# Pair scores on one core: TensorE's transposes as column-tiled matmuls, gates of two quads at a time, exponentials last

## The chip, the cores and the metric

The kernel runs on one core of one Trainium2 chip. The metric is the device time of one execution in microseconds (us). Before the change three runs took 777.18, 778.07 and 781.13 us, so the median is 778.07 us.

## The reference

There are 512 groups of 48 persons. Every person has a row of 256 numbers in a table (and one first-order number). For each group all 1,128 pairs of its members are formed, and each pair gets a score from a small network:

```python
v = person_embed[group]
iu, ju = np.triu_indices(G, k=1)
e = v[:, iu, :] * v[:, ju, :]
h = sigmoid(einsum('bpd,dh->bph', e, W1) + b1)
a = sigmoid(einsum('bph,ho->bpo', h, W2) + b2)[..., 0]
a_hat = softmax(a, axis=1)
second = einsum('bpd,bp,d->b', e, a_hat, p)
return sigmoid(first + second) * 2.0 - 1.0
```

W1 is 256 x 30, W2 is 30 x 1, all in float32. `first` is the sum of the members' first-order numbers.

## The kernel before

The work is done in 128 quads of four groups each (`QB` = 4). Sixteen blocks of eight quads share their head weights, and four quads make a step whose gates leave together. The persons of two quads (8 x 48 = 384 rows, an "oct") fill three tiles of 128 gathered rows.

For each quad, in this order:

- GpSimd gathers the members' rows from the table with indirect DMAs (`gather`, L308 to L322): two tiles behind the products of an odd quad, one behind those of an even quad. Once per block it also gathers the head rows of a later block (`gather_heads`, L324), and in every other block a second tile of them (`gather_rest`, L331).
- TensorE turns the gathered rows, so that the 256 features lie on the partitions: `transpose_quad` (L526 to L539) issues four transposes per quad into the PSUM tile `members`, for each half of the features one of 128 rows and one of 64 rows. `transpose_heads` (L541) does the same for head rows, one transpose in half of the quads.
- ScalarE copies `members` to SBUF as `ringed` (`ring_quad`, L679), with 20 columns repeated behind the end, so that "row k" of pairs is the members times the members shifted by k.
- VectorE and GpSimd multiply the pairs. The 42 ringed members give 20 whole rows and a half row per group. VectorE (`products`, L458) makes the first 11 rows in one instruction (L463), then the half row (L466), then rows up to `rows_dve(quad)` (L469). GpSimd (`multiply`, L338) makes the rest of the 20. How many rows VectorE makes is written out by hand in `ROWS_DVE` (L76), one number for each quad of a block, and in `ROWS_DVE_LAST` for the last four quads. `pairs` has two buffers: the products of a quad wait for the scores of the quad two before.
- TensorE makes the scores (`make_scores`, L548): 8 matmuls for each half (bank) of the pairs, with 431 columns, each in one of four column tiles of 32, a column tile for each of the four groups. Row 0 of a tile's 32 outputs is the pair sum weighted by p, rows 1 to 30 are the hidden units.
- The pairs that have one of the first six members go another way: ScalarE scales W1 by these head rows (`scale_weights`, L691), 62 small operations per block, and TensorE makes their scores straight from `ringed` (`make_member_scores`, L556), 48 matmuls of 42 to 47 columns in column tiles.
- ScalarE takes the tanh of both (L738, L740) into `hidden` (two buffers); SP writes the pair sums to HBM (L282).
- TensorE makes the gates (`make_gates`, L570): 12 matmuls per quad in pieces of 94 columns (`QUARTER`), again in four column tiles, with three passes that accumulate in one PSUM tile `gates_of` of 376 columns. After four quads ScalarE takes their tanh (L750) and SP writes the gates to HBM, 12 DMAs per step (L291 to L296).

TensorE's order is written out in L613 to L646. In the turn of quad q it makes the first bank's scores of q, the gates of q-1 (`gates_behind`, L585, which waits for `s_hidden`), waits for VectorE's products, transposes quad q+2, waits for GpSimd's products, makes the second bank's scores and the member scores, and in some quads a head transpose.

At the end gates and sums are fetched back (L265 early, at quad 120; L279 late, in the last quads), ScalarE takes exponentials (`weigh`, L702), VectorE pools (L492, L514) and the result leaves. The last four quads' gates and sums stay on the chip. In the last quad ScalarE's order (L722 to L734) is: tanh of the first bank, tanh of the member scores, exponentials of the late rows (which wait for `s_late`), tanh of the second bank. The last gates need that last tanh.

## Time and profile before

| | |
|---|---|
| median of three runs | 778.07 us |
| the profiled execution, its own time | 778.72 us |
| its span, first to last instruction | 777.0 us |
| TensorE matmuls busy | 748.9 us, 19976 instructions |
| TensorE weight loads busy | 428.5 us |
| VectorE busy | 747.8 us |
| ScalarE busy | 683.9 us |
| GpSimd busy | 673.0 us |
| granted TensorE clock, mean | 0.995 |

Busy times of one engine don't count twice where instructions overlap. Matmuls are pipelined and their ends are modelled, so the starts of TensorE's instructions say more than their durations. In a row of the timeline stand the start, the time until the last of the merged instructions ends, engine, line, operation, the tiles written and read, the shapes, the count, and in brackets the idle time of that engine just before, with what ended it.

### The profile page before, as it was taken

Reading aid. Unit: us, or ns where it says so; the run is one execution under the profiler, and the core shown is the slowest. Engines: PE = TensorE matmul, PEld = TensorE weight load, DVE = VectorE, ACT = ScalarE, POOL = GpSimd, SP = SyncE. Lnnn points to the kernel's source line nnn. Section 1 sums busy time; section 2 is a strip of 40 time slices with the busy share of each in tenths; the row PEclk is TensorE's granted clock in tenths of the full one; section 3 lists DMA queues with packets and bytes.
Section 4 is the critical chain, followed back from the end, with each engine's and each line's share of the span. In section 5 each row is a group of like instructions: output and inputs, shape, how many; then the busy total and the mean of one; then the engine's idle time right before and its main releaser. Section 6 shows DMA issues by size and latency. Waiting matters only on the chain.

```text
span 777.0 us, 43869 instructions
## 1 busy us (share of the span) xinstructions
PE 748.9 (96%) x19976; PEld 428.5 (55%) x19976; DVE 747.8 (96%) x441; ACT 683.9 (88%) x1675; POOL 673.0 (87%) x362
## 2 busy tenths in 40 slices
PE   4899999999999999999999999999999999999997
PEld 1454555555555555555556555555555555555553
DVE  6998999999999999999999999999999999999997
ACT  3999999898989899999999999899998999999644
POOL 7988898988888888998889898898888989889875
PEclk9999999999999999999999999999999999999998
DMA  4232323323232322423223332332223223232622
GB/s 54 49 49 39 54 45 50 51 43 48 45 59 42 50 46 39 62 46 47 47 43 54 48 52 48 47 50 45 49 44 54 48 43 53 41 50 48 181 61 60
DMA packets 25593, 40.55 MB, mean 52 GB/s; under 512 B 16764, under 2 KB 17008, under 8 KB 25408
## 3 DMA queue, kind: packets, MB, share of 16 engines
q0 software_dynamic: 10368, 28.55, 24.7%
q1 hardware_dynamic: 13592, 9.19, 4.3%
q8 instruction: 157, 2.57, 1.4%
q14 instruction: 28, 0.23, 0.1%
q10 hardware_dynamic: 1448, 0.01, 0.1%
HBM read 33.17 MB, written 4.48 MB: 48 GB/s over the span
## 4 chain that ended last, share of the span: by engine, by line
PE 87%; ACT 8%; DMA 2%; issue 2%; SPq 1%; POOL 0%; DVE 0%; DVEq 0%; ACTq 0%
PE score L551 47%; PE by_member L563 17%; PE members L537 14%; PE gates_of L575 8%; ACT scaled L698 5%; PE by_member L544 2%; ACT hidden L738 1%; DMA scaled<-sum_rows 1%; SPq L295 1%; DMA heads_rows<-in_table_dram,heads_idx 1%; ACT hidden L740 0%; ACT ringed L688 0%; DMA raw_soon<-in_r_group_dram 0%; POOL gathered L312 0%; DMA gate_rows<-gates 0%
## 5 line engine op out<-in xcount | busy, mean ns | idle before, releaser
L463 DVE TENSOR_TENSOR pairs<-members,ringed 128x3696 f32<-128x3696 f32 x128 | 512.3, 4002 | 17.6 <-ACT ringed L689 8.1
L343 POOL TENSOR_TENSOR pairs<-ringed 128x1680 f32<-128x1680 f32 (+2 forms) x128 | 453.8, 3546 | 46.7 <-PE score L551 36.1
L551 PE MATMUL score<-pairs,weights 128*32 128x431 f32 x4096 | 428.8, 533 | 1.4 <-issue 1.2
L698 ACT ACTIVATE scaled<-heads,weights 128x192 f32<-128x192 f32 (+1 forms) x992 | 418.4, 617 | 0.0
L312 POOL DMA_INDIRECT gathered<-in_table_dram,person_idx x186 | 180.5, 970 | 37.8 <-issue 30.9
L469 DVE TENSOR_TENSOR pairs<-members,ringed 128x1344 f32<-128x1344 f32 (+2 forms) x128 | 202.1, 1579 | 0.0
L563 PEld LDWEIGHTS by_member<-ringed,scaled 128*32 128x32 f32 x12288 | 158.4, 110 | 73.7 <-issue 62.7
L551 PEld LDWEIGHTS score<-pairs,weights 128*32 128x32 f32 x4096 | 114.8, 109 | 133.1 <-issue 117.7
L563 PE MATMUL by_member<-ringed,scaled 128*32 128x47 f32 (+4 forms) x12288 | 164.8, 205 | 6.5 <-ACT scaled L698 3.1
L738 ACT ACTIVATE hidden<-score,bias 128x862 f32<-128x862 f32 x127 | 125.5, 988 | 32.6 <-PE score L551 27.7
L537 PE MATMUL members<-ident,gathered 128*128 128x128 f32 (+1 forms) x512 | 128.4, 302 | 5.7 <-DMA gathered<-in_table_dram,soon_idx 3.8
L575 PEld LDWEIGHTS gates_of<-hidden,gate_w 128*32 128x32 f32 x2976 | 77.7, 109 | 53.9 <-issue 46.6
L537 PEld LDWEIGHTS members<-ident,gathered 128*128 128x128 f32 (+1 forms) x512 | 70.5, 138 | 66.1 <-issue 7.4
L575 PE MATMUL gates_of<-hidden,gate_w 128*32 128x94 f32 x2976 | 87.4, 244 | 0.5 <-issue 0.5
L740 ACT ACTIVATE hidden<-by_member,bias 128x267 f32<-128x267 f32 x127 | 61.7, 486 | 27.6 <-PE by_member L563 13.8
L688 ACT COPY ringed<-members 128x384 f32<-128x384 f32 x128 | 66.3, 518 | 8.8 <-PE members L537 8.8
L466 DVE TENSOR_TENSOR pairs<-members,ringed 128x168 f32<-128x168 f32 x128 | 41.2, 322 | 0.0
L689 ACT COPY ringed<-members 128x160 f32<-128x160 f32 x128 | 37.7, 295 | 0.0
L544 PE MATMUL by_member<-ident,heads_rows 128*128 128x128 f32 x64 | 19.4, 307 | 1.9 <-DMA heads_rows<-in_table_dram,heads_idx 1.9
L683 ACT COPY firsts_table<-gathered 128x6 f32<-128x6 f32 x64 | 14.6, 229 | 6.2 <-PE members L537 6.2
L326 POOL DMA_INDIRECT heads_rows<-in_table_dram,heads_idx x16 | 15.6, 978 | 4.9 <-issue 4.3
L750 ACT ACTIVATE gates<-gates_of,bias 128x376 f32<-128x376 f32 x31 | 17.9, 577 | 0.0
(88 smaller groups left out, 88.6 us busy)
## 6 DMA issues: line engine op xcount, KB each, us to landing
gate_rows<-gates SPq DMA_DIRECT2D x372, 5.9 KB
gathered<-in_table_dram,person_idx POOLq DMA_INDIRECT x186, 3.8
sum_rows<-hidden SPq DMA_DIRECT2D x124, 17.6 KB
scaled<-gate_rows SPq DMA_DIRECT2D x1, 1692.0 KB, 9.4
scaled<-sum_rows SPq DMA_DIRECT2D x1, 1692.0 KB, 13.8
scaled<-gate_rows SPq DMA_DIRECT2D x1, 493.5 KB, 4.2
scaled<-sum_rows SPq DMA_DIRECT2D x1, 493.5 KB, 6.1
heads_rows<-in_table_dram,heads_idx POOLq DMA_INDIRECT x24, 4.2
```

Of the source, the lines that this page charges most:

```text
L312: nc.gpsimd.indirect_dma_start(gathered[:, o % 2, j, :], None, table[:, :], bass.IndirectOffsetOnAxis(ap=idx, axis=0)).then_inc(done[o % 2 ...
L343: nc.gpsimd.tensor_tensor(rows_of(quad, k0, ROWS + 1 - k0), repeated(ringed[:, quad % STEP, :, XH:G], ROWS + 1 - k0), ring_from(quad, k0, ...
L463: nc.vector.tensor_tensor(rows_of(quad, 1, ROWS_FIRST), repeated(here[:, :, XH:G], ROWS_FIRST), ring_from(quad, 1, ROWS_FIRST), ALU.mult). ...
L469: nc.vector.tensor_tensor(rows_of(quad, k0, nk), repeated(here[:, :, XH:G], nk), ring_from(quad, k0, nk), ALU.mult).then_inc(s_edve, 1)
L537: last = nc.tensor.transpose(members[:, quad % 2, c * QB * G + col:c * QB * G + col + p1 - p0], gathered[p0:p1, slot, j, c * P:(c + 1) * P ...
L551: last = nc.tensor.matmul(score[CT * t:CT * (t + 1), quad % 2, s, 0:BANK], weights[:, c, :], pairs[:, quad % 2, c, t, s * BANK:(s + 1) * B ...
L563: last = nc.tensor.matmul(by_member[CT * t:CT * (t + 1), col:col + G - 1 - a], scaled_w[:, block % 2, c, a * BG + QB * at + t, :], ringed[ ...
L575: nc.tensor.matmul(gates_of[CT * j:CT * (j + 1), at:at + QUARTER], gate_w[:, s, :], hidden[:, quad % 2, pair:pair + QUARTER], start=(s == ...
L688: nc.scalar.copy(ringed[:, quad % STEP, :, 0:G], here)
L698: last = nc.scalar.activation(to, by, ACT.Copy, scale=weights[:, c, h:h + 1])
L738: nc.scalar.activation(by_ring, score[:, slot, :, 0:BANK], ACT.Tanh, bias=bias1[:, :]).then_inc(s_read, 1)
L740: last = nc.scalar.activation(here[:, 0:MEMBER], by_member[:, 0:MEMBER], ACT.Tanh, bias=bias1[:, :])
```

## The change

It has four parts.

1. A transpose is no longer one instruction of the transpose kind but four ordinary matmuls (`transpose`), each with 32 columns of the rows as its weights and the identity as its moving operand, into one of the four column tiles. All 128 gathered rows are contracted; the choice of rows p0 to p1 is made by the columns of the identity. This holds for the members and for the head rows.
2. The gates of two quads are made together, in twelve pieces of 188 columns (`SIXTH`) instead of 2 x 12 of 94, in the turns of even quads only. SP writes them with 8 instead of 12 DMAs per step, and the counts that others wait for follow.
3. The rows of products move: `ROWS_DVE` is 15 in quad 3 of a block (16 before) and 14 in quad 4 (15 before). GpSimd makes what VectorE gives up.
4. In the last quad the exponentials of the late rows come behind the tanh of the second bank instead of ahead of it.

```diff
-    ROWS_DVE = (15, 15, 15, 16, 15, 15, 15, 15)
+    ROWS_DVE = (15, 15, 15, 15, 14, 15, 15, 15)
...
-    QUARTER = SEG // QB
+    TWO = 2
+    SIXTHS = 6
+    SIXTH = PAIRS // SIXTHS
+    PIECES = tuple((s, j, divmod(QB * s + j, SIXTHS)) for s in range(SEGS) for j in range(QB))
+    RUNS = tuple((s, j0, j1, divmod(QB * s + j0, SIXTHS)) for s, j0, j1 in ((0, 0, QB), (1, 0, TWO), (1, TWO, QB), (2, 0, QB)))
+    GATE_DMAS = STEP // TWO * len(RUNS)
...
-                        for qq in range(STEP):
-                            quad_rows = gate_rows[STEP_B * step + QB * qq:STEP_B * step + QB * (qq + 1), :]
-                            for s in range(SEGS):
-                                part = quad_rows[:, s * SEG:(s + 1) * SEG].rearrange("t (j w) -> j t w", w=QUARTER)
-                                sp.dma_start(part, gates[s:P:GATE_STRIDE, step % 2, qq * QUARTER:(qq + 1) * QUARTER]
+                        for two in range(STEP // TWO):
+                            for s, j0, j1, (odd, k) in RUNS:
+                                g0 = STEP_B * step + QB * (TWO * two + odd)
+                                part = gate_rows[g0:g0 + QB, k * SIXTH:(k + j1 - j0) * SIXTH]
+                                sp.dma_start(part.rearrange("t (j w) -> j t w", w=SIXTH),
+                                             gates[CT * j0 + s:CT * j1:GATE_STRIDE, step % 2, two * SIXTH:(two + 1) * SIXTH]
                                              ).then_inc(s_gateout[step % 2], 16)
...
+                def transpose(to, rows, p0, p1):
+
+                    for x in range(0, P, CT):
+                        last = nc.tensor.matmul(to[x:x + CT, :], rows[:, x:x + CT], ident[:, p0:p1], start=True, stop=True)
+                    return last
+
...
-                            last = nc.tensor.transpose(members[:, quad % 2, c * QB * G + col:c * QB * G + col + p1 - p0],
-                                                       gathered[p0:p1, slot, j, c * P:(c + 1) * P], ident[p0:p1, p0:p1])
+                            at = c * QB * G + col
+                            last = transpose(members[:, quad % 2, at:at + p1 - p0], gathered[:, slot, j, c * P:(c + 1) * P],
+                                             p0, p1)
...
-                    return nc.tensor.transpose(by_member[:, col:col + rows],
-                                               heads_rows[r0:r0 + rows, slot, j, c * P:(c + 1) * P],
-                                               ident[r0:r0 + rows, r0:r0 + rows])
+                    return transpose(by_member[:, col:col + rows], heads_rows[:, slot, j, c * P:(c + 1) * P], r0, r0 + rows)
...
                 def make_gates(quad):
-                    at = quad % STEP * QUARTER
-                    for s in range(SEGS):
-                        for j in range(QB):
-                            pair = s * SEG + j * QUARTER
-                            nc.tensor.matmul(gates_of[CT * j:CT * (j + 1), at:at + QUARTER], gate_w[:, s, :],
-                                             hidden[:, quad % 2, pair:pair + QUARTER], start=(s == 0), stop=(s == SEGS - 1))
+
+                    at = quad % STEP // TWO * SIXTH
+                    for s, j, (odd, k) in PIECES:
+                        nc.tensor.matmul(gates_of[CT * j:CT * (j + 1), at:at + SIXTH], gate_w[:, s, :],
+                                         hidden[:, odd, k * SIXTH:(k + 1) * SIXTH], start=(s == 0), stop=(s == SEGS - 1))
...
                     pe.wait_ge(s_hidden, quad + 1)
                     if quad < QUADS - STEP:
-                        if quad % STEP == 0 and quad > 0:
-                            pe.wait_ge(s_gates_read, quad // STEP)
-                        make_gates(quad)
+                        if quad % 2:
+                            if quad >= STEP:
+                                pe.wait_ge(s_gates_read, (quad - 1) // STEP)
+                            make_gates(quad - 1)
...
-                        act.wait_ge(s_late, 32)
-                        weigh(all_gates[0:LATE, FG - 1, :], stat[0:LATE, DEN, FG - 1:FG])
                         act.wait_ge(s_last_score, 3)
                         nc.scalar.activation(by_ring[:, 1, :], score[:, slot, 1, 0:BANK], ACT.Tanh,
                                              bias=bias1[:, :]).then_inc(s_last_hidden, 1)
+                        act.wait_ge(s_late, 32)
+                        weigh(all_gates[0:LATE, FG - 1, :], stat[0:LATE, DEN, FG - 1:FG])
```

## Rows read from the trace of the kernel before

**Rows 1.** Page, part 1: busy us (share of span) and instructions by engine.

```profile
PE 748.9 (96%) x19976; PEld 428.5 (55%) x19976; DVE 747.8 (96%) x441; ACT 683.9 (88%) x1675; POOL 673.0 (87%) x362
```

**Rows 2.** Page, part 4: chain that ended last, share by line.

```profile
PE score L551 47%; PE by_member L563 17%; PE members L537 14%; PE gates_of L575 8%; ACT scaled L698 5%; PE by_member L544 2%; ACT hidden L738 1%; DMA scaled<-sum_rows 1%; SPq L295 1%; DMA heads_rows<-in_table_dram,heads_idx 1%; ACT hidden L740 0%; ACT ringed L688 0%; DMA raw_soon<-in_r_group_dram 0%; POOL gathered L312 0%; DMA gate_rows<-gates 0%
```

**Rows 3.** Waits, 65 to 670 us: us in total, times, longest.

```profile
POOL pairs L343 <- PE score L551: 26.2, 36, 1.1
...
POOL pairs L343 <- ACT ringed L689: 3.5, 5, 1.3
```

**Rows 4.** Timeline, VectorE: the first products of quads 8, 112 and 120.

```profile
65.39 4.01 DVE L463 TENSOR_TENSOR pairs<-members,ringed 128x3696 f32<-128x3696 f32 x1 [0.26 <-ACT ringed L689]
...
670.28 4.01 DVE L463 TENSOR_TENSOR pairs<-members,ringed 128x3696 f32<-128x3696 f32 x1
...
715.91 3.99 DVE L463 TENSOR_TENSOR pairs<-members,ringed 128x3696 f32<-128x3696 f32 x1
```

**Rows 5.** Timeline, TensorE: a head transpose, then one turn without one.

```profile
392.76 0.33 PE L544 MATMUL by_member<-ident,heads_rows 128*128 128x128 f32 x1
393.02 1.66 PE L551 MATMUL score<-pairs,weights 128*32 128x431 f32 x16
...
403.24 1.14 PE L563 MATMUL by_member<-ringed,scaled 128*32 128x47 f32 x96
404.22 1.65 PE L551 MATMUL score<-pairs,weights 128*32 128x431 f32 x16
405.66 0.70 PE L575 MATMUL gates_of<-hidden,gate_w 128*32 128x94 f32 x24
406.29 0.99 PE L537 MATMUL members<-ident,gathered 128*128 128x128 f32 x4
407.21 1.66 PE L551 MATMUL score<-pairs,weights 128*32 128x431 f32 x16
```

**Rows 6.** Timeline, ScalarE: end of quad 120's `hidden`; the tanh of quad 122.

```profile
727.13 0.49 ACT L740 ACTIVATE hidden<-by_member,bias 128x267 f32<-128x267 f32 x1
...
740.51 0.98 ACT L738 ACTIVATE hidden<-score,bias 128x862 f32<-128x862 f32 x1 [3.09 <-DMA sum_rows<-hidden]
```

**Rows 7.** Timeline, VectorE: first products of three quads, with 15 and 16 rows.

```profile
403.56 4.01 DVE L463 TENSOR_TENSOR pairs<-members,ringed 128x3696 f32<-128x3696 f32 x1
...
409.19 4.00 DVE L463 TENSOR_TENSOR pairs<-members,ringed 128x3696 f32<-128x3696 f32 x1
...
415.16 4.00 DVE L463 TENSOR_TENSOR pairs<-members,ringed 128x3696 f32<-128x3696 f32 x1
```

**Rows 8.** Timeline, GpSimd: products of quads 58 to 62; a second head gather.

```profile
357.90 3.61 POOL L343 TENSOR_TENSOR pairs<-ringed 128x1680 f32<-128x1680 f32 x1
...
363.92 2.88 POOL L343 TENSOR_TENSOR pairs<-ringed 128x1344 f32<-128x1344 f32 x1
...
369.22 3.63 POOL L343 TENSOR_TENSOR pairs<-ringed 128x1680 f32<-128x1680 f32 x1
...
374.57 3.63 POOL L343 TENSOR_TENSOR pairs<-ringed 128x1680 f32<-128x1680 f32 x1 [0.57 <-PE score L551]
...
380.60 3.62 POOL L343 TENSOR_TENSOR pairs<-ringed 128x1680 f32<-128x1680 f32 x1
...
415.46 0.95 POOL L333 DMA_INDIRECT heads_rows<-in_table_dram,heads_idx  x1 [0.30 <-issue]
```

**Rows 9.** Timeline, the end: last scores, late exponentials, VectorE's pooling.

```profile
766.26 1.75 PE L551 MATMUL score<-pairs,weights 128*32 128x431 f32 x15
...
768.63 1.14 ACT L703 ACTIVATE scaled<-scaled 112x1128 f32<-112x1128 f32 x1 [2.19 <-DMA scaled<-sum_rows]
...
770.01 1.33 DVE L492 CUSTOM_DVE_ANT_0 scaled<-scaled 112x1128 f32<-112x1128 f32 x1 [1.84 <-ACT scaled L703]
...
772.51 0.16 DVE L509 TENSOR_TENSOR stat<-stat 128x3 f32<-128x3 f32 x1
772.80 0.55 DVE L514 CUSTOM_DVE_ANT_0 last_sums<-last_sums,last_gates 96x376 f32<-96x376 f32 x1
```

More of the change, by code:

```diff
@@ L88, in group_scores_program @@
     assert RN % 2 == 0 and RINGED + MEMBER == PAIRS and BANK <= 512 and MEMBER + P <= 512 and CH * HEAD_ROWS <= 512
-    assert STEPS * STEP_B == B and TILE_ROWS == STEPS * 2 * GT and STEP * QUARTER == SEG and BLOCKS % 2 == 0
+    assert STEPS * STEP_B == B and TILE_ROWS == STEPS * 2 * GT and STEP // TWO * SIXTH == SEG and SIXTHS * SIXTH == PAIRS and TWO * SIXTHS == SEGS * QB and BLOCKS % 2 == 0
     assert GATE_ROWS <= GATE_STRIDE and REST * PACK == P and BLOCKS % PACK == 0 and P == QB * BG and 2 * FG * PAIRS + MEMBER + 2 * BANK <= CH * HEAD_ROWS * CT
@@ L261, in fetch @@
                     for h in range(2):
-                        sp.wait_ge(s_gateout[h], 16 * STEP * SEGS * ((steps + 1 - h) // 2))
+                        sp.wait_ge(s_gateout[h], 16 * GATE_DMAS * ((steps + 1 - h) // 2))
                         sp.wait_ge(s_sumout[h], sums_out(quads - 2 + h))
@@ L275, in _ @@
                         for h in range(2):
-                            sp.wait_ge(s_gateout[h], 16 * STEP * SEGS * ((STEPS - h) // 2))
+                            sp.wait_ge(s_gateout[h], 16 * GATE_DMAS * ((STEPS - h) // 2))
                             sp.wait_ge(s_sumout[h], 16 * (QUADS - STEP) // 2 + (16 * SEGS if h == 0 else 0))
@@ L748, in _ @@
                         if step >= 2:
-                            act.wait_ge(s_gateout[step % 2], 16 * STEP * SEGS * (step // 2))
+                            act.wait_ge(s_gateout[step % 2], 16 * GATE_DMAS * (step // 2))
                         nc.scalar.activation(gates[:, step % 2, :], gates_of[:, 0:SEG], ACT.Tanh,
```

## The prediction, made before the change was run

> **What bounds the kernel now.** I read the page's first part first [rows 1]: TensorE and VectorE are both busy for 96% of 777.0 us, ScalarE for 88%, GpSimd for 87%. Four engines so close together mean that the relief of one is worth only the distance to the next. The chain that ended last names the first: five lines of TensorE make up 88% of the span (47, 17, 14, 8 and 2), with the transposes of L537 at 14% and those of L544 at 2% [rows 2]. TensorE is first because the others wait for it: between 65 and 670 us GpSimd's products waited 26.2 us for a score (a buffer of `pairs` that comes free) and 3.5 us for `ringed` [rows 3].
>
> The loop's pace comes from VectorE's first product of each quad: quad 8 starts at 65.39, quad 112 at 670.28 [rows 4]. These are blocks 1 to 13, 604.9 us, 46.53 per block of eight quads.
>
> **TensorE's part.** In the timeline [rows 5] a quad without a head transpose runs: member scores 403.24 to 404.22 (0.98), the first bank's scores to 405.66 (1.44), gates, transposes from 406.29, the next scores at 407.21. From the two column-tiled kinds I take the price of one round, four tiles side by side: the member scores are 96 instructions, 24 rounds of 44.5 columns on average, 41 ns each; the scores are 16 instructions, 4 rounds of 431 columns, 361 ns each. A line through both is 4 ns + 0.83 ns per column. (A matmul of fp32 is two instructions there: 48 matmuls, 96 instructions.) For 94 columns it gives 82 ns, for the gates' six rounds 0.49 us. So the gates end at 406.15, the array then stands 0.14 us before the first transpose, and the four transposes take 0.92: 1.06 per quad. A head transpose shows what one of 128 columns costs: 0.26 us (392.76 to 393.02) [rows 5]. The four are two of 128 and two of 64 columns, so one of 64 takes (0.92 - 0.52) / 2 = 0.20. Halving the columns took off only 0.06, so most of it is fixed: entry, load of 128 columns, exit.
>
> After: a transpose becomes four matmuls in column tiles, two rounds. With 128 columns a round costs 110 ns, with 64 columns 57. Per quad 4 x 110 + 4 x 57 = 0.67 us, and nothing to drain if tiles of one kind follow each other. That saves 0.39 of 1.06, 3.1 us per block; four head transposes (0.22 and 0.11) save 0.3 more. TensorE's block goes from 46.5 to about 43.1.
>
> The trace of before has no ordinary matmul with `ident` in column tiles, so I bound this: from below by the line above, from above by the old 1.06 (a drain that stays). I take the line, since it fits three tiled kinds of very different width.
>
> A page speaks against this. The Trainium skill, "TensorE: Matmul & The Clock Gate", section "Terms", calls the transpose mode four times faster for FP32; an ordinary matmul would then cost four times per column. In the rows it is a factor of two: 0.06 us for 64 columns is 0.9 ns per column, against 2 x 0.83 for two rounds. The trace doesn't agree, but the factor makes the third rival below.
>
> **The gates.** Six rounds of 188 columns cost 0.96 per two quads, against 2 x 0.49 now: nothing. They run in every other turn, so the wait for `s_hidden` stands in even turns alone; behind it are the transposes and the second scores. That burst of 0.96 fits, since the odd turn is shorter by as much. The gate DMAs fall from 12 to 8 per step on SP's queue, with the sums' DMAs behind them; that frees SP and costs nothing. The only long wait of ScalarE for such a DMA is the 3.09 us at 740.51, behind the early fetch [rows 6], and it stays.
>
> **What is late next.** The rows handed over decide it.
> - VectorE: a quad of 15 rows takes 5.63 from start to start (403.56 to 409.19), one of 16 rows 5.97 (to 415.16) [rows 7], so a row is 0.34. A block goes from 121 rows to 119: 7 x 5.63 + 5.29 = 44.7.
> - GpSimd: an even quad with one gather takes 4.78 (369.22 to 374.57 less its wait of 0.57), an odd one with two 6.03 (374.57 to 380.60), a head gather adds 1.24 (357.90 to 363.92 is 6.02), a second one 0.30 + 0.95 in six of the thirteen blocks; a row is 3.61 - 2.88 = 0.73 [rows 8]. Block: 4 x 4.78 + 4 x 6.03 + 1.24 + 0.58 = 45.06; the old 4-row quad brought this down to 44.3, the new 6-row quad lifts it to 45.8.
> - ScalarE stays as it is: 683.9 us [rows 1] over 16 blocks, 42.7 per block.
>
> So GpSimd takes over at 45.8, one per cent below today's 46.53, with VectorE 1.1 and TensorE 2.7 behind it. The gathers move on no other queue; the gather for a quad's transposes is issued about a quad and a half ahead, as before.
>
> **The sum**, against the profiled execution (778.72, span 777.0):
> - Blocks 1 to 13: 13 x 45.8 = 595.4 against 604.9, 9.5 less. I allow 0.1 per block for waits that remain (GpSimd and VectorE may drift apart by more than a quad, so most are absorbed): 8.2.
> - Block 14 (670.28 to 715.91, 45.63 [rows 4]) has no head gathers, so GpSimd's sum is 44.0 and VectorE sets it with 44.7: 0.9.
> - Block 0: nothing. ScalarE scales two blocks' weights there; even at 65.39 VectorE waits for ScalarE's `ringed` [rows 4].
> - TensorE's lag: quad 120 leaves VectorE at 715.91 + 5.62 = 721.5, but its `hidden` is ready only at 727.62 [rows 6], 6.1 later. With TensorE free this is transposes 0.67, scores 1.5, two tanhs 1.5 and some 0.2 of hand-over, 3.9: 2.1 less, I take 2.
> - Last quads: behind the stall that ends at 740.51 TensorE goes on with hardly a rest, and the transposes of quads 125 to 127 lie there, 0.39 each: I take 1 less.
> - Late exponentials: the old order starts them when their data lands (768.63, after a wait of 2.19), and the last tanh comes behind them. The new order puts that tanh first, 0.6 us, from 768.0, where the last scores end: the exponentials begin at 768.6 again. VectorE's pooled sum (770.01) and its small operations until 772.67 follow from the exponentials, and the final product at 772.80 waits for those as much as for ScalarE [rows 9]. So VectorE is late next, and of ScalarE's shorter tail 0.1 is left.
>
> Together 12.2: 766.5. The median of the runs shown, 778.07, lies 0.65 below this execution, so I predict 766.
>
> **The rivals.**
> 1. The waits only change their name: GpSimd now waits for `ringed` or a score in the heavy quads 2 to 4 of a block, where its load is bunched (6.02 + 6.03 + 1.25 + 5.5). If a quarter of the old waits (29.7 us over 13 blocks, 2.3 per block [rows 3]) is left, a block takes 46.4 and only the ends gain: about 773; with a third 775. For it: four engines with 43 to 46 us of work per block. Against it: two buffers of `pairs` and four of `ringed` decouple the engines by more than the 2 us in question. 0.15.
> 2. Slower by the same hand-over: GpSimd now carries 1.5 us more per block, and the change loses as soon as more than 1.0 of the old 2.3 per block stays (0.7 for the step up to 46.53, 0.3 for the 4 us won at the ends). If all stays, 45.8 + 2.3 = 48.1, 13 x 1.6 = 21 us more, less 4 at the ends: 795; with half 780. Against it: the waits of GpSimd were for TensorE's score nine times in ten [rows 3], and TensorE gets 3.4 per block shorter. 0.06.
> 3. Slower by the transposes themselves: at four times 0.9 ns, 384 columns take 1.38 us against 1.06, 0.32 more per quad, and TensorE stays the bound: 126 x 0.32 = 40 more, 818. The Trainium skill's sentence above would have it so. It decides from 1.06 us per quad on; below 1.0 TensorE is out of the way. Against it are the tiled rows above. 0.04.
> 4. More than forecast: no remaining waits and the stall near 740 shorter, down to 760. Less isn't possible with GpSimd's 595.4 and ScalarE's block 0. 0.05.
>
> **How the numbers follow.** The forecast has 0.70, its own range is 761 to 771. The likeliest alternative is rival 1, so the range goes up to 776 and down to 760. A measurement of this kernel can tell about 0.5% from no change, here 3.9 us: faster is below 774.2, slower above 782. Faster: the forecast, rival 4 and a small part of rival 1, 0.77. Same: most of rival 1 and a part of rival 2, 0.13. Slower: 0.10.
>
> **What would show it.** Right: from the first transpose of a quad to the next scores 0.67 us, 32 instructions in one run without a gap before or after; GpSimd's waits for scores nearly gone, its products of 2016 elements 17 times and none of 1344; quads 8 to 112 in 595 to 598 us; the waits for TensorE on VectorE gone; the final product of VectorE directly behind its small operations. Wrong: transposes above 1.0 us; GpSimd with over 10 us of waits between quads 8 and 112; VectorE's products slower than 5.63 per quad, or GpSimd's than 3.62, when TensorE reads denser; or a loop that falls below 45 us per block, which would mean that GpSimd's gathers aren't the fixed cost that I take them for.

## The result, and the profile after

| | before | after |
|---|---|---|
| median of 12 runs each, us | 778.43 (776.91 to 781.13) | 773.6 (770.02 to 780.25) |
| profiled execution (its span), us | 778.72 (777.0) | 772.51 (770.8) |
| first products of quads 8, 112, 120, us | 65.39, 670.28, 715.91 | 65.48, 661.74, 706.66 |
| from quad 120 to the end of the span, us | 61.1 | 64.1 |

The ratio is 0.9949 with an interval of 0.9924 to 0.9974: faster by half a per cent, where 1.5 per cent was forecast. The median of 773.6 us lies inside the stated range of 760 to 776, near the 773 of the first rival, but not by that rival's mechanism, as the waits below show. The page after, parts 1, 3 and 4 (the row of an instruction queue is packets, MB, share of 16 engines):

```profile
PE 711.5 (92%) x22520; PEld 472.6 (61%) x22520; DVE 735.4 (95%) x441; ACT 677.9 (88%) x1675; POOL 696.9 (90%) x362
...
q8 instruction: 177, 2.90, 1.5%
...
PE 76%; ACT 10%; issue 7%; POOL 5%; DMA 1%; DVE 0%; another core or an unknown queue 0%; POOLq 0%; DVEq 0%
```

Beside [rows 1], TensorE is busy for 37 us less, but it carries out 2,544 matmuls more, with as many loads. In the chain "issue", time in which an engine waited for nothing that the profile shows, now has 7% (2% before). The same queue and chain on the page of before:

```profile
q8 instruction: 157, 2.57, 1.4%
...
PE 87%; ACT 8%; DMA 2%; issue 2%; SPq 1%; POOL 0%; DVE 0%; DVEq 0%; ACTq 0%
```

The packets of this queue are 16,384 bytes each. 22,520 matmuls and 22,520 loads, divided by 177 packets, are 254 instructions per packet; before, 39,952 by 157 are also 254. With the semaphore instructions in TensorE's stream (388 after, 358 before) both are 257. So I read a packet as 256 of TensorE's instructions: its program is fetched in pieces while it runs. The waits below bear this out.

VectorE's first products of quads 8, 112 and 120, beside [rows 4]:

```profile
65.48 4.01 DVE L473 TENSOR_TENSOR pairs<-members,ringed 128x3696 f32<-128x3696 f32 x1 [0.29 <-ACT ringed L704]
...
661.74 4.00 DVE L473 TENSOR_TENSOR pairs<-members,ringed 128x3696 f32<-128x3696 f32 x1
...
706.66 4.00 DVE L473 TENSOR_TENSOR pairs<-members,ringed 128x3696 f32<-128x3696 f32 x1
```

Blocks 1 to 13 take 596.3 us (595.4 and 1.3 of waits were forecast, less than 0.5 off), block 14 44.9. Everything up to quad 120 came as forecast: 9.25 us gained. What is missing of the 12.2 lies behind it: 3 us lost where 3.1 were to be gained. The waits of 65 to 670 us, beside [rows 3]:

```profile
PE by_member L578 <- issue: 12.0, 27, 1.2
...
PE members L539 <- issue: 3.2, 7, 1.0
POOL pairs L353 <- ACT ringed L704: 3.2, 5, 1.3
...
PE gates_of L589 <- issue: 1.9, 2, 1.3
PE score L566 <- issue: 1.8, 3, 0.7
```

GpSimd's products no longer wait for scores, as predicted. But TensorE now waits 19.5 us for "issue" (with 0.6 in the head transposes). The same view of before has only

```profile
PE by_member L563 <- issue: 1.8, 5, 0.4
...
PE members L537 <- issue: 0.8, 1, 0.8
...
PE gates_of L575 <- issue: 0.5, 2, 0.3
```

The timeline of TensorE after, a burst of gates, the transposes behind it, and one wait:

```profile
416.45 1.17 PE L589 MATMUL gates_of<-hidden,gate_w 128*32 128x188 f32 x24
417.41 0.87 PE L539 MATMUL members<-ident,gathered 128*32 128x128 f32 x32
418.06 1.66 PE L566 MATMUL score<-pairs,weights 128*32 128x431 f32 x16
...
424.67 1.50 PE L578 MATMUL by_member<-ringed,scaled 128*32 128x47 f32 x89
427.40 0.28 PE L578 MATMUL by_member<-ringed,scaled 128*32 128x42 f32 x7 [1.23 <-issue]
```

The gates take 0.96, the transposes 0.65 (0.67 was forecast). The member scores, 0.98 in [rows 5], stop for 1.23 us in the middle of one run of matmuls, and the profile shows nothing that released them.

Where the waits stand in TensorE's program settles what they are. Count its loads, matmuls and semaphore instructions in order of start: 34 of the 41 waits from 65 to 670 us, 17.7 of the 19.4 us in this count, come at number 193 or 194 of each 256 (counted from 0). Such places lie as many instructions apart as a packet holds. In that stretch no block of 256 begins sooner than 2.2 us after the start of the fetch that brings it, and that fetch starts, in the median, 1.2 us after TensorE has entered the block ahead.

In the tail the waits are longer:

```profile
711.48 0.52 PE L578 MATMUL by_member<-ringed,scaled 128*32 128x44 f32 x33 [1.51 <-issue]
...
727.36 2.37 PE L566 MATMUL score<-pairs,weights 128*32 128x431 f32 x10 [3.78 <-issue]
...
759.31 0.66 PE L578 MATMUL by_member<-ringed,scaled 128*32 128x44 f32 x47 [2.83 <-issue]
```

The DMA view says what it waited for. From 716.8 to 725 us the queues carried

```profile
q1 hardware_dynamic: 285, 1.29, 46.9%
q0 software_dynamic: 89, 0.26, 25.2%
```

and no packet of q8 started; from 725 to 728 there is one:

```profile
q1 hardware_dynamic: 260, 1.10, 89.8%
q0 software_dynamic: 40, 0.12, 9.9%
q8 instruction: 1, 0.02, 2.0%
```

It starts at 725.06, and TensorE goes on at 727.36. The other stalls have the same distance: 2.23 at 711.48, 2.25 at 427.40, 2.58 at 759.31. So what ends them is an instruction block whose fetch started late. The longest one costs more than itself: TensorE did nothing from 723.6 to 727.3 us, and from 727 to 730 the granted clock is 0.50, the lower of its two levels (1.2 in place of 2.4 GHz). The ten matmuls of 431 columns at 727.36 take 1.44 us until the gates start; in a second trace of this kernel (e4 below), after a stall of 0.90 and at a clock of 1.00, the same ten take 0.76.

The end of the kernel, ScalarE and then VectorE, beside [rows 9]:

```profile
762.15 0.62 ACT L745 ACTIVATE scaled<-score,bias 128x431 f32<-128x431 f32 x1 [1.64 <-PE score L566]
762.67 1.13 ACT L718 ACTIVATE scaled<-scaled 112x1128 f32<-112x1128 f32 x1
```

```profile
764.04 1.33 DVE L502 CUSTOM_DVE_ANT_0 scaled<-scaled 112x1128 f32<-112x1128 f32 x1 [3.55 <-ACT scaled L718]
...
766.79 0.55 DVE L524 CUSTOM_DVE_ANT_0 last_sums<-last_sums,last_gates 96x376 f32<-96x376 f32 x1
```

The tanh now precedes the exponentials, and VectorE's final product stands right behind its small operations, as predicted. What this order is worth by itself was not measured.

### The profile page after: what moved, and what is told of

It is laid out like the page before. It is cut to its first block, busy times and chain, and to the rows that moved or that the text cites. A ratio compares the mean times of both kernels' runs of the same rounds, so it can differ in the third digit from the quotient of the medians.

```text
span 770.8 us, 48863 instructions
## 1 busy us (share of the span) xinstructions
PE 711.5 (92%) x22520; PEld 472.6 (61%) x22520; DVE 735.4 (95%) x441; ACT 677.9 (88%) x1675; POOL 696.9 (90%) x362
## 4 chain that ended last, share of the span: by engine, by line
PE 76%; ACT 10%; issue 7%; POOL 5%; DMA 1%; DVE 0%; another core or an unknown queue 0%; POOLq 0%; DVEq 0%
PE score L566 40%; PE by_member L578 18%; PE members L539 9%; ACT scaled L713 7%; PE gates_of L589 7%; POOL pairs L353 3%; PE by_member L539 2%; POOL gathered L322 2%; ACT hidden L753 1%; ACT hidden L755 1%; DMA heads_rows<-in_table_dram,heads_idx 1%; ACT ringed L703 0%; DMA raw_soon<-in_r_group_dram 0%; POOL heads_rows L336 0%; ACT ringed L704 0%
## 5 line engine op out<-in xcount | busy, mean ns | idle before, releaser
L353 POOL TENSOR_TENSOR pairs<-ringed 128x1680 f32<-128x1680 f32 (+1 forms) x128 | 477.5, 3730 | 14.2 <-ACT ringed L704 6.4
L578 PEld LDWEIGHTS by_member<-ringed,scaled 128*32 128x32 f32 x12288 | 173.1, 110 | 83.1 <-issue 64.5
L566 PEld LDWEIGHTS score<-pairs,weights 128*32 128x32 f32 x4096 | 144.1, 110 | 116.8 <-issue 107.6
L578 PE MATMUL by_member<-ringed,scaled 128*32 128x46 f32 (+4 forms) x12288 | 181.7, 205 | 21.3 <-issue 16.4
L479 DVE TENSOR_TENSOR pairs<-members,ringed 128x1344 f32<-128x1344 f32 (+1 forms) x128 | 191.3, 1495 | 0.0
L539 PEld LDWEIGHTS members<-ident,gathered 128*32 128x32 f32 x4096 | 115.1, 111 | 37.4 <-issue 22.2
L539 PE MATMUL members<-ident,gathered 128*32 128x128 f32 (+1 forms) x4096 | 121.3, 249 | 7.9 <-DMA gathered<-in_table_dram,soon_idx 3.8
L589 PE MATMUL gates_of<-hidden,gate_w 128*32 128x188 f32 x1488 | 76.7, 325 | 7.3 <-ACT heads L759 4.1
L589 PEld LDWEIGHTS gates_of<-hidden,gate_w 128*32 128x32 f32 x1488 | 55.1, 110 | 41.2 <-ACT heads L759 15.2
L539 PE MATMUL by_member<-ident,heads_rows 128*32 128x64 f32 (+1 forms) x512 | 26.2, 261 | 2.4 <-DMA heads_rows<-in_table_dram,heads_idx 1.7
```

The lines of the kernel that those rows point to most:

```text
L353: nc.gpsimd.tensor_tensor(rows_of(quad, k0, ROWS + 1 - k0), repeated(ringed[:, quad % STEP, :, XH:G], ROWS + 1 - k0), ring_from(quad, k0, ...
L479: nc.vector.tensor_tensor(rows_of(quad, k0, nk), repeated(here[:, :, XH:G], nk), ring_from(quad, k0, nk), ALU.mult).then_inc(s_edve, 1)
L539: last = nc.tensor.matmul(to[x:x + CT, :], rows[:, x:x + CT], ident[:, p0:p1], start=True, stop=True)
L566: last = nc.tensor.matmul(score[CT * t:CT * (t + 1), quad % 2, s, 0:BANK], weights[:, c, :], pairs[:, quad % 2, c, t, s * BANK:(s + 1) * B ...
L578: last = nc.tensor.matmul(by_member[CT * t:CT * (t + 1), col:col + G - 1 - a], scaled_w[:, block % 2, c, a * BG + QB * at + t, :], ringed[ ...
L589: nc.tensor.matmul(gates_of[CT * j:CT * (j + 1), at:at + SIXTH], gate_w[:, s, :], hidden[:, odd, k * SIXTH:(k + 1) * SIXTH], start=(s == 0 ...
```

## The experiments

"Loop" is the time between the first products of quads 8 and 112, "tail" from quad 120 to the end of the span, "waits" TensorE's waits for "issue" from 65 to 670 us, "fetches" the packets of q8 in that stretch, from the DMA view. Member scores and transposes are the mean time from the first matmul of a group to the first of the next, over about 100 groups of the timeline between 65 and 660 us. The ratios, with their intervals, are to the kernel before as it ran beside each kernel, so they differ a little from the quotient of two medians here.

Loop, tail and what follows come from one trace each, and such figures scatter. Four kernels whose TensorE and row split in the loop are those of the change have loops of 596.3, 595.1, 594.1 and 599.4 (after, e4, e8, e3), and e1 and e16, which differ in the tail alone, 594.9 and 599.5. So a difference of less than 5 us between two loops shows nothing by itself.

| kernel | median us | ratio | loop | tail | waits | fetches | us per fetch | member scores | transposes |
|---|---|---|---|---|---|---|---|---|---|
| before | 778.4 | | 604.9 | 61.1 | 3.1 | 128 | 4.73 | 1.19 | 0.93 |
| after | 773.6 | 0.9949 | 596.3 | 64.1 | 19.5 | 146 | 4.14 | 1.39 | 0.77 |
| e1 | 775.2 | 0.9966 (0.9941 to 0.9991) | 594.9 | 64.9 | 11.1 | 146 | 4.14 | 1.51 | 0.70 |
| e2 | 774.3 | 0.9941 (0.9921 to 0.9961) | 593.1 | 64.9 | 10.9 | 147 | 4.12 | | |
| e3 | 768.0 | 0.9851 (0.9787 to 0.9915) | 599.4 | 57.7 | 15.6 | 145 | 4.17 | | |
| e4 | 771.5 (one run) | | 595.1 | 63.4 | 23.0 | 146 | 4.14 | | |
| e5 | 811.0 | 1.0422 (1.039 to 1.0453) | 627.8 | 65.1 | 40.0 | 148 | 4.09 | 1.45 | 0.89 |
| e6 | 773.9 | 0.9951 (0.9933 to 0.9968) | 602.4 | 58.3 | 0.7 | 120 | 5.04 | 1.21 | 0.92 |
| e7 | 786.7 | 1.0111 (1.0083 to 1.014) | 612.5 | 62.7 | 3.0 | 126 | 4.80 | | |
| e8 | 773.7 | 0.9941 (0.992 to 0.9963) | 594.1 | 65.1 | 19.5 | 146 | 4.14 | | |
| e9 | 782.6 | 1.0053 (1.0039 to 1.0066) | 607.2 | 64.8 | 6.8 | 129 | 4.69 | 1.32 | 0.82 |
| e10 | 785.3 | 1.0094 (1.0072 to 1.0115) | 607.6 | 61.5 | 7.1 | 138 | 4.38 | 1.26 | 0.83 |
| e11 | 801.3 | 1.029 (1.0273 to 1.0307) | 621.9 | 65.2 | 2.7 | 119 | 5.08 | 1.21 | 1.04 |
| e12 | 763.0 | 0.9789 (0.9773 to 0.9806) | 593.5 | 57.3 | 0 | 108 | 5.60 | | |
| e13 | 754.0 | 0.9675 (0.9659 to 0.9691) | 585.5 | 56.7 | 0 | 109 | 5.55 | | |
| e14 | 762.5 | 0.979 (0.9773 to 0.9807) | 590.0 | 57.9 | 2.6 | 92 | 6.58 | | |
| e15 | 759.0 | 0.9734 (0.9718 to 0.975) | 590.0 | 56.5 | 0.7 | 118 | 5.13 | | |
| e16 | 777.4 | 0.997 (0.9946 to 0.9993) | 599.5 | 61.5 | 14.9 | 145 | 4.17 | | |
| e17 | 770.7 | 0.989 (0.987 to 0.9909) | 595.1 | 61.5 | 5.5 | 132 | 4.58 | 1.44 | 0.62 |
| e18 | 766.5 | 0.9822 (0.9805 to 0.984) | 595.5 | 59.4 | 4.8 | 132 | 4.58 | 1.45 | 0.62 |

**The row split.** GpSimd set the new loop, so giving rows back to VectorE should have helped.

```diff
-    ROWS_DVE = (15, 15, 15, 15, 14, 15, 15, 15)
+    ROWS_DVE = (15, 15, 15, 15, 15, 15, 15, 15)     # e1; e2 has the old (15, 15, 15, 16, 15, ...)
```

> The changed kernel with 15 rows for VectorE in every quad of a block (120 instead of 119). Theory A: GpSimd paces the changed loop (no gap in front of its products from quad 18 on), and a row handed back takes 0.73 us per block from it: 45.8 falls to 45.05, VectorE rises to 45.0. Quads 8 to 112 take 586 to 590 us (596 in the changed kernel), the whole 6 to 9 us less than the changed kernel, about 766 us. Theory B: TensorE's waits for its own instructions (12 us on the member scores between 65 and 670 us, against 1.8 before) pace the loop; then the rows make no difference and it stays within 2 us of the changed kernel.

> The changed kernel with the old distribution of rows (16 in quad 3, 121 per block). Theory A: VectorE paces the loop with 7 x 5.63 + 5.97 = 45.4 per block, GpSimd needs 44.3; quads 8 to 112 take 590 to 593 us, the whole 3 to 6 us less than the changed kernel, so the rows handed to GpSimd cost time. Theory B: no difference from the changed kernel beyond 2 us.

Theory B came out for e1: its loop is 594.9, within 2 us of the changed kernel's, and the whole gained nothing. e2's loop, 593.1, touches the upper end of theory A, but its whole is 774.3, so A missed there too. With GpSimd 0.7 us per block lighter (e1), something else held the loop at 45.8 us per block, and TensorE still waited 11 us for "issue", about half of it (5.3) at number 193 or so of 256.

**The bulk fetch.** In e3 only 64 of 1,128 columns of the gates and sums are fetched; the answers lack the rest.

```diff
-[(dst[:, 0:FG - 1, :], rows[0:whole, :] ...
+[(dst[:, 0:FG - 1, 0:64], rows[0:whole, 0:64] ...
```

> The changed kernel, but both fetches of gates and sums at the end bring only 64 of 1128 columns (the rest of the pooling works on what lies in the buffer). Theory A2: TensorE's two long waits for its own instructions in the last quads (3.8 and 2.8 us) come from the fetch that shares the DMA engines; without its bulk they shrink below 0.5 us each, ScalarE's wait for the sums' DMA goes as well, and from quad 120 to the end it takes 4 to 7 us less than 64.1 us, with quads 8 to 112 at 596 as before. Rival: the waits come from TensorE's larger number of instructions alone; then they stay and the end takes the same 63 to 64 us.

The tail falls from 64.1 to 57.7, and it has two stalls left:

```profile
726.62 1.28 PE L566 MATMUL score<-pairs,weights 128*32 128x431 f32 x10 [0.49 <-issue]
...
755.80 0.67 PE L578 MATMUL by_member<-ringed,scaled 128*32 128x44 f32 x47 [0.48 <-issue]
```

So the fetches of gates and sums, the early one of 3.4 MB above all, are what delays the instruction blocks in the tail. (The stall at 711.48 stands ahead of them: SP issues the early fetch at 718.48.) The loop, expected as before, is 3 us longer, which is within the scatter. A second trace of the changed kernel (e4) has a tail of 63.4 with five stalls over 0.5 us, the longest 2.39 and 3.06 us; three of them come at the same places of the program as in the first, the one of 3.78 being 0.90 here.

**The parts alone.** e5 is the kernel before with `transpose` of the change and nothing else; e6 is the changed kernel with the old transposes, row split and exponentials; e7 the kernel before with the new row split.

> The kernel before with the column-tiled transposes alone (old gates, 121 rows per block on VectorE, old order at the end). Theory A: the transposes carry the gain, TensorE is out of the way and VectorE's 45.4 per block paces: quads 8 to 112 in 590 to 594 us (605 before), the whole 770 to 774 us. TensorE has 24 matmul and load instructions more per quad than in the changed kernel, so its waits for its own instructions, 19 us between 65 and 660 us there against 3 before, are at 15 us or more. Rival: the gain needs the gates of two quads; then it stays above 776 us.

> The kernel before with the gates of two quads alone. Theory A: TensorE stays the bound, as 0.96 us per two quads replaces 2 x 0.49; quads 8 to 112 in 602 to 606 us, the whole 775 to 779 us; with fewer instructions TensorE's waits for its own instructions stay at 3 us or less in the loop. Rival: fewer instructions and fewer gate DMAs are worth something by themselves, 3 us or more.

> The kernel before with the new distribution of rows alone (119 per block on VectorE). Theory A: TensorE paces the old loop with 46.5 per block, GpSimd's extra 1.5 us per block go into its waits (30 us in the loop, then about 11), VectorE's waits grow by 9: quads 8 to 112 in 604 to 608 us, the whole 777 to 781 us. Rival: VectorE had a share in the old bound; then 3 us or more are won.

All three missed their theory A. The transposes, priced at 0.4 us saved per quad, cost 32 us when they stand alone; the gates, priced at nothing, give the whole gain of the change by themselves. The waits of e5, 65 to 670 us:

```profile
PE by_member L568 <- issue: 15.1, 30, 2.0
PE gates_of L580 <- issue: 10.7, 16, 1.2
PE members L529 <- issue: 10.4, 16, 1.1
...
PE score L556 <- issue: 3.8, 7, 1.1
```

and of e6, where it is TensorE's only such line:

```profile
PE by_member L573 <- issue: 0.7, 3, 0.3
```

e5 adds 56 TensorE instructions per quad (64 for 8) and e6 takes 24 away (24 for 48, on average). e5's fetches stand 4.09 us apart in the loop, as close as those of the changed kernel, and 39.6 of its 40.0 us of waits come at number 193 or 194 of each 256: it is held by its instruction blocks. e7 shows that the row split fits only the lighter TensorE: beside the TensorE of before it costs 7.6 us in the loop, where about 3 at most were expected; what makes it cost so much was not tried.

**Queueing or use.** Do the blocks wait behind the gathers' bytes, or are they used up too fast? e8 gathers half of each row, with the second half of the features left at zero and the wrong persons.

```diff
-gathered[:, o % 2, j, :], None, table[:, :],
+gathered[:, o % 2, j, 0:WIDTH // 2], None, half_rows,
```

> The changed kernel, but each indirect gather of members brings 129 instead of 258 numbers per row, from a table read as half rows (wrong persons, and the second half of the features is zero); instructions and their times stay. Theory A3: the fetches of TensorE's instructions queue behind the gathers' packets on the DMA engines; with half of the bytes TensorE's waits for its own instructions between 65 and 660 us fall from 19 to below 8 us, the loop stays at 595 to 597 us, since GpSimd's gather instructions cost it the same, and the time varies less between executions. Rival: the waits come from the rate at which TensorE uses up instructions; then they stay at 15 to 21 us.

The gathers' queue carried 12.99 MB in the loop in place of 23.40, and the waits stayed at 19.5 us, as the rival had it. Within the loop it isn't the gathers' bytes.

**Wider tiles.** Half (e9, e10) or a quarter (e11) of the transposes' 64 instructions, in the changed kernel with e1's rows (e9, e11) and in the kernel before (e10):

```diff
-for x in range(0, P, CT):
-    last = nc.tensor.matmul(to[x:x + CT, :], rows[:, x:x + CT], ident[:, p0:p1], start=True, stop=True)
+for x in range(0, P, 2 * CT):
+    last = nc.tensor.matmul(to[x:x + 2 * CT, :], rows[:, x:x + 2 * CT], ident[:, p0:p1], start=True, stop=True)
```

> The changed kernel with two column tiles of 64 in place of four of 32 in every transpose, and with VectorE's rows 15 in all quads (as in e1). That halves the instructions which the transposes add: 32 less per quad, 16 instruction fetches less in all (161 for 177). Theory (TensorE's instructions can be fetched at one block of 16 KB per 4.1 us at most, and both the changed kernel with 4.14 and the transposes alone with 4.10 between fetches run at that limit): in the loop the fetches stand about 4.5 us apart, TensorE's waits for its own instructions fall from 11 (e1) to under 5 us, quads 8 to 112 take 586 to 590 us, the whole 764 to 769. Rival (the waits come from something else in ordinary transposes, or the loop is held by GpSimd and VectorE waiting for each other): 593 to 596 for the loop and 772 to 776 for the whole, as in e1. If two tiles of 64 don't run side by side, a quad's transposes take above 0.9 us in place of 0.66, which the timeline would show.

> The kernel before with the transposes alone made as ordinary matmuls, in two column tiles of 64 (e5 had four of 32 and took 811). 172 fetches in place of 188. Theory (supply limit): 172 fetches at 4.1 us are 705 us, no longer the bound; the loop falls from e5's 627.8 to 592 to 602 us, the whole to 766 to 776, TensorE's waits for instructions from 40 to under 12 us. Rival (ordinary fp32 transposes cost e5 its 32 us in another way, by what they do to the array or to PSUM): 800 or more.

> The changed kernel with one ordinary matmul of 128 columns per transpose (48 instructions less per quad than with tiles of 32, 153 fetches), rows 15 in all quads. Theory: hardly a wait for instructions (under 2 us in the loop). The transposes lose what overlapping tiles bring, 0.66 us per quad at the least and the old 1.06 at the most; with 1.0 TensorE is back at 45.6 us per block and the loop takes 592 to 600 us, the whole 768 to 776; with 0.7 it goes as e9. Rival (fewer instructions bring nothing): 773 to 780 with waits above 8 us.

The waits fell in all three, in e9 (6.8, expected under 5) and e11 (2.7, under 2) not quite as far as expected; the times did not follow and lie outside what theory and rival gave, e9's and e11's above both. The transposes themselves became longer, and the neighbours with them. In e9:

```profile
405.23 1.66 PE L567 MATMUL score<-pairs,weights 128*32 128x431 f32 x16
406.81 0.89 PE L540 MATMUL members<-ident,gathered 128*64 128x128 f32 x16
407.63 0.57 PE L567 MATMUL score<-pairs,weights 128*32 128x431 f32 x4
```

From the scores, tiles of 32, to the transposes, tiles of 64, it takes 1.58 us where 1.44 is the rule, and the transposes 0.82. With 128 columns (e11) they take 1.04 and TensorE alone sets the loop. e10 still saves 26 us against e5, as a limited supply of instructions would have it, but doesn't get below the kernel before. These three changed two things at once and didn't settle the matter.

**The instructions alone.** The member scores are 192 instructions per quad. Made with two head rows' columns in one matmul, they have the same number of columns and half the instructions; the undisturbed group takes 0.92 us in place of 0.97. Left out are the scores of every second head row, whose columns are filled with products of the row above.

```diff
-for a in range(XH):
+for a in range(0, XH, 2):
+    n = 2 * (G - 1 - a) - 1
...
-    by_member[CT * t:CT * (t + 1), col:col + G - 1 - a], ... ringed[:, quad % STEP, c * QB + t, a + 1:G],
+    by_member[CT * t:CT * (t + 1), col:col + n], ... flat_ring[:, x:x + n],
```

> The changed kernel with the member scores made in 24 matmuls of 85 to 93 columns in place of 48 of 42 to 47: the same columns in all, so the same array time (12 rounds at 4 + 0.83 x 89 ns = 0.94 us against 0.98), but 96 TensorE instructions less per quad, 48 fetches less (129 for 177). Left out: the member scores of every second head row (its columns are filled with products of the row above). Theory (TensorE's instruction supply): its waits for instructions fall from 19 to 21 us to under 3 in the loop, a member score group takes 0.95 us evenly in place of 1.39 on average; the loop is then GpSimd's alone and stays at 594 to 597, and the tail from quad 120 loses its stalls, 57 to 60 in place of 64: whole 763 to 769. Rival (the stalls are the bulk fetch's or the array's own): waits above 8 us in the loop, whole 771 to 775.

> e1 (the changed kernel with VectorE's rows 15 in all quads) with the same half of the member scores' instructions. Theory (instruction supply held e1 at 594.9 for the loop): 586 to 590 us from quad 8 to 112, quad 120 at 696 to 699, the whole 755 to 763. Rival (VectorE and GpSimd wait for each other in bunches, whatever TensorE's instructions): the loop stays at 593 to 596, the whole is 765 or more.

> The kernel before with the same half of the member scores' instructions (157 fetches become 109), the same part left out. In it a member score group took 1.19 us on average where the fastest took 0.98. If the supply already cost it these 0.2 us per quad, 1.9 us per block with the shorter group, TensorE's block falls from 46.5 to 44.7 and VectorE or GpSimd bound it at 45.3 to 46: loop 590 to 599, whole 764 to 772. If the supply only limits where instructions were added: loop 601 to 605, whole 774 to 779.

> e5 (the kernel before with the column-tiled transposes alone, 811 us) with the same half of the member scores' instructions, 140 fetches in place of 188. Theory (supply): 140 fetches need no more than 580 us at 4.1 each, TensorE's block is 41 to 43 us, and VectorE and GpSimd bound the loop at 590 to 598 in place of 627.8; the whole 760 to 771, at least 40 less than e5. Rival (column-tiled fp32 transposes hold up the array or PSUM by themselves): 795 or more.

All four came out on the supply's side and none as its rival; e13, e14 and e15 are 1 to 2 us shorter than the range that was given for the whole. e15 beside e5 is the clearest: the same column-tiled transposes, 48 fetches less, 811.0 to 759.0 us, and of e5's 40.0 us of waits this is left:

```profile
PE by_member L571 <- issue: 0.7, 4, 0.2
```

e13's loop is 585.5, with TensorE waiting for VectorE and for nothing else of length:

```profile
PE score L567 <- DVE pairs L474: 33.6, 52, 0.7
...
POOL pairs L354 <- ACT ringed L707: 1.6, 2, 1.3
DVE pairs L474 <- ACT ringed L707: 1.3, 3, 0.6
```

So VectorE and GpSimd, at 45.0 per block, don't get in each other's way. In e14 the kernel before runs at 762.5 with half of these instructions, and VectorE sets its loop with 45.4 per block. So the number of instructions held the kernel before too, but not by late blocks: it had only 3.1 us of waits for "issue". Its member scores are slow in some quads of each block of eight and not in others. From the first matmul to the last they take 1.66 us in one quad, 1.05 to 1.21 in three and 0.93 to 0.96 in four, and the 56 steps of over 0.1 us between two of its matmuls lie evenly over the numbers of 256. What makes them is not shown; with half of the instructions 12 are left. e15 is 3.5 us below e14, but their loops are the same, 590.0, set by VectorE: they don't tell what the transposes are worth there.

**What can be had with the full computation.** e16 is e1 with the early fetch cut into six pieces, one per quad from 120 to 125, and with VectorE's small operations ahead of its last pooled sum. e17 also tiles only the transposes of 64 columns; e18 asks for the six pieces at quads 120 to 123.

```diff
+for j, p0, p1, col in parts:
+    for c in range(CH):
+        at = c * QB * G + col
+        if p1 - p0 == P:
+            nc.tensor.transpose(members[...], gathered[:, slot, j, c * P:(c + 1) * P], ident[:, :])
+        else:
+            last = transpose(members[...], gathered[:, slot, j, c * P:(c + 1) * P], p0, p1)
```

> The changed kernel with VectorE's rows 15 in all quads (e1), the early fetch of 3.4 MB cut into six pieces which SP issues one per quad from quad 120 to 125, each behind that quad's sums, and VectorE's small operations for the last answers put ahead of the last pooled sum. Theory (the bulk fetch holds up instruction fetches in the tail): the loop stays at 593 to 596 us, but from quad 120 to the end it takes 57 to 61 us in place of 64.9, the whole 766 to 771. Rival (the same bytes hold up the same instruction fetches, only later): 771 to 776.

> e16, and of a quad's four transposes only the two of 64 columns in column tiles (0.20 to 0.11 us each); those of 128 columns (0.26 to 0.22) and the head transposes in the old form. 35 instructions less per quad, 17 fetches less (160). A quad's transposes take about 0.85 us with the switch into the old form, where it was 0.66 tiled and 1.06 before. Theory (supply held e1's loop at 594.9, the array itself needs 43 us per block): waits for instructions under 7 us, loop 588 to 594, whole 760 to 768. Rival (as in e9, where the longer transposes took back what the supply gave): loop 596 to 606, whole 769 to 780.

> e17 with the six pieces of the early fetch at quads 120, 121 (two), 122 (two) and 123, in place of one per quad from 120 to 125. Theory (in e17 the last sums landed at 756.9, and VectorE and TensorE waited 6.4 us for them on the path to the end): the loop as in e17 (595), no wait of VectorE for sums over 1 us, from quad 120 to the end 56 to 59 us in place of 61.5, the whole 764 to 768. Rival (closer pieces hold up instruction fetches again, as the bulk did): TensorE stalls of 1 to 3 us come back in the tail and the whole stays at 769 to 772.

e16 missed, with a time above theory and rival: its sums landed so late that VectorE stood still for 6.1 us, and a stall of 3.63 us came at 760. e17, at 770.7, gained beside e16 but missed its theory (760 to 768) and lies where its rival put it (769 to 780), with its loop, 595.1, between the two; its last sums were late as well:

```profile
DVE scaled L501 <- DMA scaled<-sum_rows: 6.4, 1, 6.4
PE members L679 <- DVE stat L501: 6.4, 1, 6.4
```

In e18 these two are gone but for 2.1 us of TensorE's. One stall of 2.02 us came back (733.98), so the rival had a part, but the tail is 59.4, just above the expected 56 to 59, and the whole 766.5, as expected and below the kernel before (778.4) and the change (773.6). Its transposes take 0.61 us with 36 instructions, less than the 0.65 of 64:

```profile
407.34 0.44 PE L555 MATMUL members<-ident,gathered 128*128 128x128 f32 x2
407.71 0.43 PE L539 MATMUL members<-ident,gathered 128*32 128x64 f32 x16
407.95 1.63 PE L572 MATMUL score<-pairs,weights 128*32 128x431 f32 x16
```

(The rows are from e17, which has the same transposes.) The old form entered from the gates is dearer by the change of shape: the gates take 1.10 on average in place of 1.00.

## Why the prediction was wrong

The direction held, and so did the sum up to quad 120; the size was two to two and a half times too large (12.2 us against 6.2 between the two profiled executions and 4.8 between the medians).

- **The transposes' price**: right, 0.65 for 0.67. The third rival's factor of four, which the Trainium skill, "TensorE: Matmul & The Clock Gate", section "Terms", would have had, gives 1.38; the trace disagrees.
- **The loop**: right as a number, 596.3 us with GpSimd almost without gaps, and in part by luck. The step "TensorE's block goes from 46.5 to about 43.1", which put TensorE 2.7 us behind GpSimd, was wrong. The quad of [rows 5], behind which the next member scores start at 408.69, takes 5.45 us; eight of these and four head transposes are 44.5, and the 2 us that are missing of 46.5 were not looked for. They lie in the member scores: I took them from one quad, 0.98; over 102 quads of before their mean is 1.19. After, it is 1.39. So TensorE needs about as long as GpSimd does, the two limits lie together at 45 to 46 us per block, and e1 and e2 could take the one away without a gain. That it was TensorE that held them, e13 shows: e1 with half of the member scores' instructions has 585.5.
- **The step that failed** is a term that the sum leaves out: it prices the columns of the transposes and puts their instructions, 56 more per quad, at nothing. "Nothing to drain if tiles of one kind follow each other" is right for the array. At the rate that the fetches of e5 and of the changed kernel reach, 4.1 us for 256 instructions, 56 instructions are 0.90 us (an estimate from these rows), more than twice the 0.39 that they save. The transposes alone cost 32 us (e5); with the gates, which give back 24 per quad, and the new rows, the change gains 4 to 5, no more than the gates by themselves (e6).
- **The gates at nothing**: wrong. They gain 4 to 5 us by themselves (e6, 773.9), and with 24 instructions less per quad the waits for "issue" fall from 3.1 to 0.7 us in the loop. By one trace each, 2.5 us lie in the loop and 2.8 in the tail (602.4 and 58.3 beside 604.9 and 61.1).
- **TensorE's lag, 2 less, and the last quads, 1 less**: wrong in sign, 3 us lost in place of 3.1 gained. This is the whole difference between 12.2 and 6.2. These steps gave TensorE its array time, at the very place where 3.4 MB in the DMA queues keep its instruction blocks away (e3: 6.4 us of the tail).
- **The late exponentials**: the order came as described; no run tells its 0.1 us from nothing.
- **The rivals**: the first gave 773, and 773.6 was measured, but the waits that it counted on, GpSimd's for scores and `ringed`, are 3.2 us where it needed 7 or more; the number is a coincidence. e7 shows that the second had its place (the row split costs 7.6 us in the loop while TensorE is late); e5 went to 811, near the third rival's 818, by a mechanism that none of them named.

That TensorE's program comes in blocks of 256 instructions is read above from the packets. The Trainium skill, "Advanced Engine Details and Errata", section "ISA Cache", has the same: a cache line of 16 KB, 256 instructions. The trace agrees with this size. A late one cost up to 3.78 us here.

Not shown are the following. Why a fetch starts only about when TensorE enters the block ahead was not tried; in the loop none stands closer to the one before it than 3.2 us in any kernel here, and 4.1 us is the closest mean. That this mean is a limit is inferred from e5, e12 and e15. What slows the member scores away from the block limits, in the kernel before and in e1, is open. So is why e7 costs 7.6 us. And the spread of the changed kernel's runs, 770 to 780, was not traced to its cause.

## What to carry to other kernels

Count TensorE's instructions beside its columns: a split into column tiles multiplies them, and here 56 small matmuls and loads per quad cost more in supply than they saved on the array (e5). Look at the packets of the instruction queue and at waits for "issue" on a TensorE that otherwise runs without rest, and count whether they come every 256 instructions. Take the price of a group from all of its instances and not from one: the 0.98 of one quad hid a mean of 1.19. Merge small matmuls first, tile only where much time is saved per instruction, and keep bulk transfers away from the stretches in which the program is dense.

## What was not expected of the hardware

- TensorE stops within a run of matmuls when the next 16 KB of its program are late: 17.7 of 19.4 us of such waits after, and 39.6 of 40.0 in e5, come at one place of each 256 instructions. The stalls looked at end 2.2 to 2.6 us after the fetch starts.
- With the member scores' instructions halved and as many columns on the array, the kernel before falls by 2.1% and e5 by 6.4%.
- Tiles of 64 columns lengthen not only the transposes (0.82 for 0.66) but the scores ahead of them (1.58 for 1.44).
